# LayerNorm applied by ScalarE instead of VectorE, early statistics for groups 2 and 3 of the first layer, and a new order of steps

## The edit

ScalarE applies a normalisation as one activation per tile, `Identity(rstd * x + shift)` with `shift = -mean * rstd`, and VectorE then multiplies and adds the modulation rows over a whole group. GpSimd computes `shift` with two more small operations for each group. ScalarE also writes the 16-bit high half of h (`high_h`).

```diff
             def rstd_of(name, which=0):      # GpSimd
-                        p = g % 2
+                        p = home(l, g) if name in "xh" else g % 2
                         pool.wait_ge(sem(name + "_mv"), nth(l, g))
+                        O.tensor_tensor(shift[p][:, :], mv[p][:, :, 0], minus1[:, :], ALU.mult).then_inc(sem("pool_chain"), 1)
                         link(O.tensor_tensor(veps[p][:, :], mv[p][:, :, 1], eps[:, which, :], ALU.add))
-                        O.tensor_tensor(rstd[p][:, :], veps[p][:, :], neghalf[:, :], ALU.pow).then_inc(sem(name + "_rstd"), 1)
+                        link(O.tensor_tensor(rstd[p][:, :], veps[p][:, :], neghalf[:, :], ALU.pow))
+                        O.tensor_tensor(shift[p][:, :], shift[p][:, :], rstd[p][:, :], ALU.mult).then_inc(sem(name + "_rstd"), 1)
...
+            def normed(o, src, p):           # ScalarE: x_hat, normalise, x2_hat, z_hat
+                for t in range(TT):
+                    last = S.activation(o[:, t, :], src[:, t, :], ACT.Identity, bias=shift[p][:, t:t + 1], scale=rstd[p][:, t:t + 1])
...
+            def high_h(l, g):                # ScalarE
+                S.activation(hsplit[:, g // 2, in_half(g), 0:D], hn[g % 2][:, :, :], ACT.Copy).then_inc(sem("h2_high"), 1)
...
-            def modulate(l, g, o, scale, shift, done):    # VectorE
-                for t in range(TT):
-                    last = V.scalar_tensor_tensor(out=o[:, t:t + 1, :], in0=X[:, g * TT + t:g * TT + t + 1, :],
-                                                  scalar=mv[p][:, t, 0:1], in1=row(l, g, scale, t),
-                                                  op0=ALU.subtract, op1=ALU.mult)
-                link(last)
-                for t in range(TT):
-                    last = V.scalar_tensor_tensor(out=o[:, t:t + 1, :], in0=o[:, t:t + 1, :], scalar=rstd[p][:, t:t + 1],
-                                                  in1=row(l, g, shift, t), op0=ALU.mult, op1=ALU.add)
+            def modulate(l, g, h, scale, shift, done):
+                h = by_batch(h)
+                link(V.tensor_tensor(h, h, rowg(l, g, scale), ALU.mult))
+                V.tensor_tensor(h, h, rowg(l, g, shift), ALU.add).then_inc(sem(done), 1)
...
-            def normalise(l, g):             # VectorE, four tensor_scalar a group
-                    last = V.tensor_scalar(hn[p][:, t, :], src, mv[p][:, t, 0:1], rstd[p][:, t:t + 1], ALU.subtract, ALU.mult)
```

`add_ffn` of the first layer shrinks in the same way, and `split_h` keeps only its subtraction on VectorE. In the first layer, groups 2 and 3 get their own `st6`, `mv`, `veps`, `rstd` and `shift`, in a part of the weight array that is still free, and their `h_tok` and `hn` lie in the buffer `yg` (`home(l, g)` is g there, and g % 2 in the second layer):

```diff
+        own = 11 * TT
+        st6 += [flat(w1_free, D + n * own, [TT, 6]) for n in range(2)]
+        mv += [flat(w1_free, D + n * own + 6 * TT, [TT, 2]) for n in range(2)]
...
+        h_tok += [yg[:, p, 0, :, :] for p in range(2)]
+        hn += [yg[:, p, 1, :, :] for p in range(2)]
```

`PLAN` is written anew for all steps. `down`, `keep_y`, `turn_x`, `turned_x` and the shared experts' closing steps, which a fixed rule placed before (the down products two units behind the up products), are entries of the list now. What stands ahead of the first gather, cut to the steps that the text speaks of:

```diff
-    x_stats 0 0, x_stats 0 1, x_rstd 0 0, x_rstd 0 1, modulate_tok 0 0, modulate_tok 0 1, h_stats 0 0, ...
-    split_lo 0 to 9 (next_weights 0 to 8 after them), x_rows 0 0, x_rows 0 1, split_lo 10, place 0 0, indices 0 0,
-    x_stats 0 2, gather 0 0 0, x_rstd 0 2, x_stats 0 3, gather 0 0 1, modulate_tok 0 2,
-    x_rstd 0 3, gather 0 0 2, h_stats 0 2, gather 0 0 3, modulate_tok 0 3, h_rstd 0 2, gather 0 0 4,
-    normalise 0 2, h_stats 0 3, gather 0 0 5, turn_hn 0 2, h_rstd 0 3, ...
+    x_stats 0 0, ... normalise 0 0, x_stats 0 2, h_rstd 0 1, x_stats 0 3, x_rstd 0 2, ... x_rstd 0 3, x_hat 0 2,
+    ... x_hat 0 3, ... modulate_tok 0 2, ... modulate_tok 0 3, ... h_stats 0 2, h_rstd 0 2, ... normalise 0 2,
+    ... h_stats 0 3, h_rstd 0 3, ... normalise 0 3, split_lo 0 to 5 (next_weights 0 to 4), x_rows 0 0, x_rows 0 1,
+    split_lo 6, place 0 0, split_lo 7, indices 0 0, gather 0 0 0, next_weights 5 to 7, turn_hn 0 2, gather 0 0 1,
+    turn_hn 0 3, gather 0 0 2, ... gather 0 0 3, ... gather 0 0 4, ...
```

More of the change, by code:

```diff
@@ L361, in build @@
         rstd = [sb(f"rstd{p}", [P, TT]) for p in range(2)]
+        shift = [sb(f"shift{p}", [P, TT]) for p in range(2)]
+        minus1 = sb("minus1", [P, TT])
         hn = [sb(f"hn{p}", [P, TT, D]) for p in range(2)]
@@ L437, in build @@
         h16 = [flat(bufc[p], 3 * T, [T], F16) for p in range(2)]
+        own = 11 * TT
+        st6 += [flat(w1_free, D + n * own, [TT, 6]) for n in range(2)]
+        mv += [flat(w1_free, D + n * own + 6 * TT, [TT, 2]) for n in range(2)]
+        veps += [flat(w1_free, D + n * own + 8 * TT, [TT]) for n in range(2)]
+        rstd += [flat(w1_free, D + n * own + 9 * TT, [TT]) for n in range(2)]
+        shift += [flat(w1_free, D + n * own + 10 * TT, [TT]) for n in range(2)]
+        h_tok += [yg[:, p, 0, :, :] for p in range(2)]
+        hn += [yg[:, p, 1, :, :] for p in range(2)]
         qT = [flat(bufq[p], 0, [T]) for p in range(2)]
@@ L495, in b1, with home @@
             return 4 + w * FC + c
+        def home(l, g):
+            return g if l == 0 else g % 2
         def nth(l, g):
@@ L560, in do, with unit_call @@
                     steps[name](*args)
+            def unit_call(name, u):
+                kind = "_" + units[u][0] if name == "down" else ""
+                do(name + kind, u, *units[u][1:])
             plan = {}
-            for u, place, calls in PLAN:
-                plan[(u, place)] = [(name, *map(int, args)) for name, *args in (c.split() for c in calls.split(", "))]
-            def at(u, place):
-                for call in plan.get((u, place), ()):
-                    do(*call)
-            do("setup")
-            last = len(units)
-            for u in range(min(u for u, _ in plan), max(u for u, _ in plan) + 1):
-                if 0 <= u + 2 < last and units[u + 2][0] == "block" and starts_chunk(units[u + 2][3]):
-                    do("turn_x", *units[u + 2][1:])
-                    do("turned_x", *units[u + 2][1:])
-                at(u, 0)
-                if 0 <= u < last:
+            for u, calls in PLAN:
+                plan[u] = [(name, *map(int, args)) for name, *args in (c.split() for c in calls.split(", "))]
+            do("setup")
+            for u in range(min(plan), max(plan) + 1):
+                if 0 <= u < len(units):
                     do("up_" + units[u][0], u, *units[u][1:])
                     do("gelu_" + units[u][0], u, *units[u][1:])
-                at(u, 1)
-                if 0 <= u - 2 < last:
-                    what = units[u - 2]
-                    do("down_" + what[0], u - 2, *what[1:])
-                    if what[0] == "block" and ends_chunk(what[3]):
-                        do("keep_y", u - 2, *what[1:])
-                    elif what[0] == "shared" and what[2] == NSH * FC - 1:
-                        do("shared_cols", u - 2, what[1])
-                at(u, 2)
-                if 0 <= u - 4 < last and units[u - 4][0] == "shared" and units[u - 4][2] == NSH * FC - 1:
-                    do("shared_turn", units[u - 4][1])
-                    do("shared_add", units[u - 4][1])
-                at(u, 3)
+                for name, *args in plan.get(u, ()):
+                    if name in ("down", "keep_y"):
+                        unit_call(name, *args)
+                    else:
+                        do(name, *args)
             do("finish")
@@ L670, in y_load @@
                         sp.wait_ge(sem(f"y_out{ck % 2}"), y_done(ck))
-                if l == 1 and h == 0:
+                if l == 0 and h == 0:
+                    sp.wait_ge(sem("x_base"), 2 + p + 1)
+                    sp.wait_ge(sem("hn_turned"), 2 + p + 1)
+                elif l == 1 and h == 0:
                     sp.wait_ge(sem("x_ffn"), 2 + p + 1)
@@ L737, in turn_hn @@
             def turn_hn(l, g):
+                n = home(l, g)
                 pe.wait_ge(sem("hn"), nth(l, g))
-                transposes(bank[g % 2][0], lambda t: hn[g % 2][:, t, :], sem("hn_turned"))
+                if n >= 2:
+                    pe.wait_ge(sem("hT"), nth(l, g) - 2)
+                transposes(bank[g % 2][0], lambda t: hn[n][:, t, :], sem("hn_turned"))
             def keys(l, g):
                 pe.wait_ge(sem("hnT"), nth(l, g))
+                if home(l, g) >= 2:
+                    pe.wait_ge(sem("x_at"), 1)
                 mm(bank[g % 2][1][:, :], wk, hnT[g % 2][:, :]).then_inc(sem("k_ready"), 1)
@@ L1014, in split_hi @@
                 if n == NE:
+                    act.wait_ge(sem("hn"), G)
                     act.wait_ge(sem("b2_made"), 1)
@@ L1021, in split_hi, with x_hat, normalise, x2_hat @@
                 S.activation(w1[:, n, 0, :], stage[:, n % STG, :], ACT.Copy, scale=WSCALE).then_inc(sem("w1_hi"), 1)
+            def normed(o, src, p):
+                for t in range(TT):
+                    last = S.activation(o[:, t, :], src[:, t, :], ACT.Identity, bias=shift[p][:, t:t + 1], scale=rstd[p][:, t:t + 1])
+                return last
+            def x_hat(l, g):
+                act.wait_ge(sem("x_rstd"), nth(l, g))
+                if g >= 2:
+                    act.wait_ge(sem("mod_cols"), 1)
+                normed(h_tok[g], X[:, tiles(g), :], g).then_inc(sem("x_hat"), 1)
+            def normalise(l, g):
```

(123 more changed lines are left out.)

## The program it belongs to

```
mod = (silu(c) @ wmod);  sa, ca, ga, sb, cb, gb = mod           # gates kept at |g| >= 0.25
# layer 0
h = layernorm(x) * (1 + ca) + sa
x = x + ga * linear_attention(h)       # normalises h again, keys softmax over tokens, + h
h = layernorm(x) * (1 + cb) + sb
x = x + gb * layernorm_affine(moe(h) + h)                       # top-2 of 8 experts, gelu
# layer 1
h = layernorm(x) * (1 + ca) + sa
x = x + ga * softmax_attention(h)
h = layernorm(x) * (1 + cb) + sb
x = x + gb * (mean of 2 shared experts(h) + moe(h))
# layernorm(x) = (x - mean) / sqrt(var + eps)
```

## The kernel as it stood

| | before |
|---|---|
| median of 3 runs | 426.85 us |
| the profiled execution's own time | 426.73 us |
| its span in the trace | 425.0 us |
| TensorE matmuls busy | 332.3 us (78%) |
| VectorE busy | 254.2 us (60%) |
| ScalarE busy | 204.7 us (48%) |
| GpSimd busy | 225.1 us (53%) |
| mean granted TensorE clock | 0.899 of full |

### Its profile

How to read it: one execution, slowest core, us unless ns; L and a number is a source line. 1 busy time by engine, 2 the same in 40 slices (tenths; PEclk the granted TensorE clock), 3 DMA queues, 4 the chain that set the end, 5 groups by cost and what they waited for, 6 DMA issues and landing times.

```text
span 425.0 us, 9851 instructions
## 1 busy us (share of the span) xinstructions
PE 332.3 (78%) x2994; PEld 274.9 (65%) x2994; DVE 254.2 (60%) x965; ACT 204.7 (48%) x565; POOL 225.1 (53%) x259
## 2 busy tenths in 40 slices
PE   6476410489996919899999888999998988999950
PEld 3145310479995919778997434698997756888830
DVE  3999997977985207954288798434994215121113
ACT  2224311386552514576965346576653543665520
POOL 7210204874877577876046168606376677673440
PEclk9869655699998877999999999999998998999995
DMA  7773166243155115113000511201051145131014
GB/s 235 280 298 97 53 195 189 73 155 100 39 172 150 44 51 145 36 46 48 2 26 32 158 29 33 52 2 40 15 91 51 44 121 131 41 52 30 32 38 148
DMA packets 28112, 37.97 MB, mean 89 GB/s; under 512 B 4520, under 2 KB 17288, under 8 KB 28064
## 3 DMA queue, kind: packets, MB, share of 16 engines
q1 hardware_dynamic: 22176, 25.18, 18.8%
q0 software_dynamic: 5888, 12.16, 12.2%
HBM read 28.08 MB, written 9.25 MB: 88 GB/s over the span
## 4 chain that ended last, share of the span: by engine, by line
PE 46%; POOL 18%; DVE 14%; DMA 10%; issue 8%; ACT 2%; SPq 1%; POOLq 0%; ACTq 0%; DVEq 0%
PE pY L697 17%; PE pA L697 13%; PE pH L697 13%; POOL xrow L1612 8%; POOL ytok L1620 7%; DMA xrow<-xtok,x_at 5%; POOL rstd L1573 3%; DMA xtok<-hrow 2%; PE pT L911 2%; DVE ysb L1498 2%; DVE st L1146 1%; PE pA L701 1%; DMA yg<-ytok 1%; ACT g L1109 1%; DVE hn L1240 1%
## 5 line engine op out<-in xcount | busy, mean ns | idle before, releaser
L1109 ACT ACTIVATE g<-pH,vecs 128x128 f32<-128x128 f32 x368 | 105.1, 372 | 94.3 <-PE pH L697 93.0
L1620 POOL DMA_INDIRECT ytok<-ysb,y_at x92 | 93.3, 1014 | 81.9 <-DVE ysb L1498 58.4
L1612 POOL DMA_INDIRECT xrow<-xtok,x_at x92 | 93.4, 1015 | 63.0 <-issue 25.1
L697 PE MATMUL pY<-w,g 128*128 x736 | 105.6, 288 | 7.4 <-ACT g L1109 3.7
L697 PEld LDWEIGHTS pY<-w,g 128*128 128x128 f32 x736 | 94.5, 198 | 12.9 <-issue 9.2
L697 PE MATMUL pH<-xsT,w 128*128 128x128 f16 x1104 | 82.7, 227 | 0.2 <-ACT g L1109 0.2
L697 PEld LDWEIGHTS pH<-xsT,w 128*128 x1104 | 71.8, 102 | 6.0 <-issue 3.9
L1498 DVE TENSOR_SCALAR ysb<-pY,wt 128x128 f32<-128x128 f32 x92 | 26.3, 343 | 56.3 <-PE pY L697 56.3
L911 PE MATMUL pT<-ident,xrow 128*128 128x128 f16 x184 | 16.5, 234 | 31.5 <-DMA xrow<-xtok,x_at 30.9
L911 PEld LDWEIGHTS pT<-ident,xrow 128*128 128x128 f16 x184 | 12.4, 104 | 35.8 <-DMA xrow<-xtok,x_at 33.5
L1117 ACT ACTIVATE g<-pH,vecs 128x512 f32<-128x512 f32 x32 | 22.0, 688 | 27.1 <-PE pH L697 25.2
(11 more groups left out here) (213 smaller groups left out, 538.3 us busy)
## 6 DMA issues: line engine op xcount, KB each, us to landing
stage<-in_w SPq DMA_DIRECT2D x18, 256.0 KB, 3.1
w<-in_w SPq DMA_DIRECT2D x18, 256.0 KB, 6.7
yg<-ytok SPq DMA_DIRECT2D x16, 256.0 KB, 3.8
rows<-rows_dram SPq DMA_DIRECT2D x2, 1536.0 KB, 8.6
rows<-rows_dram SPq DMA_DIRECT2D x2, 1280.0 KB, 7.3
xtok<-hrow SPq DMA_DIRECT2D x8, 260.0 KB, 6.3
xrow<-xtok,x_at POOLq DMA_INDIRECT x92
ytok<-ysb,y_at POOLq DMA_INDIRECT x92
```

The lines of the kernel that those rows point to most:

```text
L697: return nc.tensor.matmul(o, w, x, start=start, stop=stop)
L1109: last = S.activation(tc(g32[:, u % GR, :], c), tc(pH[u % 2], c), ACT.Gelu, bias=vecs[:, bass.ds(e * FC + b1(l * NE, c), 1)], scale=1.0 / ...
L1612: O.indirect_dma_start(out=xrow[:, ck % 2 * CH + PLACE[i], :], out_offset=None, in_=xtok[l][h], in_offset=bass.IndirectOffsetOnAxis(ap=x_a ...
L1620: O.indirect_dma_start(out=ytok[l][h], out_offset=bass.IndirectOffsetOnAxis(ap=y_at[:, h, i:i + 1], axis=0), in_=ysb[:, ck % 2 * CH + PLAC ...
```

## A guess before measuring

VectorE was taken to bound the time to the first store, GpSimd's gathers the chain behind, then a nearly full TensorE. Gains of 2 + 2 + 5.6, about 10 us, and a later term left at 2 us led to 415 us, range 404 to 428.

## On the chip

The edit cost 2.6% of the run time.

The kernel after takes 437.45 us (median of 10 runs, 433.91 to 438.17), the kernel before 425.81 us beside it (median of 10, 422.37 to 428.70). The ratio is 1.0255 with a 95% interval of 1.0215 to 1.0296. The forecast of 415 us, 404 to 428, was on the wrong side.

The account below looks back on a forecast made before the run.

Parts of the forecast that it names:

- ScalarE's part: In the queue of the gelus, where TensorE was full: some 1.5 us more per normalised group, about 35 us in all.
- freer placing of the down products and less VectorE work: After the early stages: may pay for ScalarE's and GpSimd's extra work, leaving this term at a gain of 2 us.
- The store of the first half would start 2 us earlier: First half's token store: VectorE's savings, against about 10 us of groups 2 and 3 work ahead, start it about 2 us earlier.
- VectorE's saving: Before the first half's store: four modulations, each eight operations of about 348 ns becoming two, save some 5.6 us.
- A quicker store would give another 2 us: First half's token store: with fewer weight loads beside it, it may take less than 9.32 us, counted as 2 us.
- The third chunk would arrive 5.6 us earlier: GpSimd's first eight gathers: four inverse deviations, some 1.4 us each, made beforehand, so the third chunk arrives about 5.6 us earlier.
- An earlier start would be mostly kept: From the third chunk on: TensorE is nearly full with unchanged work, so an earlier start is mostly kept.
- The strongest way to the other side: Full stages: normalisations before gelus starve TensorE, 1 us for some 16 groups, and longer chains delay later stores: 432 us.
- GpSimd's longer chain: On GpSimd: each later inverse deviation takes some 0.6 us more, giving back some of the gain.

## Looking back

### Why the prediction was wrong

The forecast was 415 us, and the kernel took 437.45. The main cause of the outcome is ScalarE's time for a normalised group. Four activations of one tile each keep it busy for 1.65 us, where VectorE's plain normalisation took 1.13 us. They stand in series with the rest of the chain, and in ScalarE's one queue, in front of copies that TensorE waits for. With one activation of 0.825 us over the whole group, everything else unchanged (all four tiles then take the first tile's scale and shift), the kernel took 428.19 us: 1.70 of the 2.55 percentage points came back, and the last half's tokens were stored at 311 us instead of 322 (313 before). Whether the series or the queue costs more is not separated by any run.

The second cause is smaller, and lies in the new list. In the profiled executions, from the last half's store to the end only the router and experts are left, and that took 115.2 us instead of 111.6, and 115.4 with one activation a group: 3.6 and 3.8 us that the normalisation has no part in. The list places the experts' down products later there, and ScalarE's gelus then wait for them, 30.8 us in this stretch where it was 1.0. With the down products two units behind the up products again, and nothing else changed, this last stretch took 110.2 us, and its 372 up products kept TensorE busy for 27.3 us instead of 30.1.

**The step that failed** is the one that priced ScalarE's part: "some 1.5 us more for each normalised group, about 35 us in all", which "freer placing of the down products and less VectorE work may pay for", so that a gain of 2 us was left. The size was near (1.65 us a group in the trace); its effect was not: the four activations in place of one cost about 7 us (1.70% of 425.8), and the placing of the down products cost some 3 us in the last stretch where it was to pay. The forecast treated ScalarE's extra work as load beside the path. The groups' chain is a path of its own: statistics, deviation, activations, modulation, transposes. A modulation that took 2.3 us on one engine takes 1.65 us on ScalarE and then 1.40 us on VectorE. Busy time did leave VectorE (254.2 to 229.0 us), but each group came later. With the normalisation on ScalarE in the old order, and nothing else changed, the kernel took 447.71 us against 425.61, and the delay grew from 3 us at the first store of tokens to 21 us at the last.

Point by point:

- **The store of the first half would start 2 us earlier.** It was issued at 60.8 us instead of 58.8. VectorE's saving was over-priced. The forecast took eight operations of a modulation at their mean of 348 ns and halved that, a saving of 1.4 us. The row's own busy time, 9.1 us for 32, makes the eight 2.3 us, of which half is 1.15; and the two large operations took 1.4 us in place of them, so that 0.9 us was saved, or 3.5 us for four modulations and not 5.6. And the chain ran through GpSimd and ScalarE there, where the early normalisation of group 2 stood in front of the copy that the logits wait for. With one activation a group the store came at 57.3 us, near the forecast.
- **A quicker store would give another 2 us.** It gave nothing. Before, the first gather waited for the store's transfer, though the block indices were ready at 66.2 us. With fewer weight loads beside it the transfer was quicker (4.5 us instead of 9.3), but the indices themselves were only ready at 69.6 us, and the gather started at 69.86 us against 69.47. With one activation a group it started at 66.4 us.
- **The third chunk would arrive 5.6 us earlier**, with four deviations gone from the gathers' queue. Its rows were turned 3.1 us earlier, at 87.11 us against 90.25; with one activation a group at 82.5 us. Meanwhile the first unit's up product started 3.6 us later (83.22 against 79.66), since the attention of groups 2 and 3 was now in front of it on TensorE, at a granted clock of 0.50 of full (1.2 GHz): eight products of values took 1.92 us there and 1.05 us in the kernel before.
- **An earlier start would be mostly kept.** Until 123 us TensorE was in fact ahead, with 642 matmuls against 612 before. By 170 us the lead was gone, 965 and 965 (with one activation a group it was 1017). The third of the four stores of tokens was issued 1.4 us later than before, the last one 8.2 us later, and the program ended 11.8 us later.
- **The strongest way to the other side** named ScalarE's normalisations in front of gelus, 1 us a group, at 432 us. That was near in size. Of its two causes the delayed stores showed, 8.2 us at the last one; that gelus as such starve TensorE was not shown. Slower by over 1% was given 0.13.
- **GpSimd's longer chain**, 0.6 us a group, was a minor term, as priced: without its two operations in the old order the kernel took 444.99 us instead of 447.71, within the measurement's uncertainty.

The order is not innocent either, but it is no simple addend. The new order and buffers with the normalisation left on VectorE took 442.63 us, slower than the whole change: early work of groups 2 and 3 delayed the first store to 66.0 us, and moving normalisations off VectorE bought back some of that. The late down products are no simple addend either. ScalarE's gelus wait for down products for 55.9 us after and 1.0 us before. With the down products moved forward to where they had been in relation to the up products, that wait went and the last stretch got shorter, but the last half's store came 21.7 us later and the kernel took 452.98 us.

What stays open: why down products two units behind cost so much ahead of the last store in the new list, and so whether the 3.8 us behind it could be had back without a loss; how much the early attention in front of the first unit costs; and whether three engines instead of two cost something as such (2.0% remained in the old order with one activation).

The Trainium skill, page "ScalarE: Activation LUTs", section "Rules for kernel authors", sends additions and multiplications to VectorE, and budgets about 0.3 us for each activation with a pointer bias plus 0.83 ns an element. That gives, as an estimate from the page, 0.41 us for one tile and 0.72 us for four in one instruction. The traces show 0.493 and 0.825 us from start to end of one, 20% and 15% above that, but here the scale is a column too and not the bias alone. In a row of four, each small one cost 0.41 us busy. The page "Perfetto Trace Analysis", section "Optimizing Scalar/DVE Operations", gives ScalarE a larger overhead for each instruction on SBUF than VectorE, and says that larger operations can improve throughput where the engine is saturated. These traces agree in direction: 0.41 against 0.28 us busy for the same tile, and half the time for the group with one operation. ScalarE was busy for only 54% of the span here, and the larger operation helped all the same.

### What to carry to other kernels

When work moves to an idler engine, price it by a row with the same source and destination memory and the same shape on that engine, and ask first whether the result is waited for: a chain that crosses engines gets longer even when the busiest engine gets lighter. Scalars that differ from tile to tile force one instruction a tile, and on ScalarE four small activations took 1.65 us where a large one over the same elements took 0.825. Read a group's cost from its busy time: VectorE's modulation was busy for 2.3 us, and the mean of one instruction times their number gives 2.8. A list of steps is fitted to its durations: test it together with the work that it orders, as either half alone here was slower than the whole change. And split the span at an event that all versions have, such as a store, before a suspect is dropped: late down products looked harmless by the total and cost some 3 us in the last stretch.

### What the runs showed that was not expected

- An activation of 128 x 128 from SBUF to SBUF with scale and bias as columns took 493 ns, of 128 x 512 825 ns; the gelu of 128 x 128 out of PSUM, 372 ns. In a row of four, the activations were busy for 1.65 us and the gelus for 1.14 us.
- Down products three units behind instead of two cost 11.8% in the old order (476.73 us), and two behind instead of about three cost a further 15 us in the new one. Neither was foreseen by any theory. Yet behind the last store the later placing is the slower one in both lists: 121.9 us with three behind against 111.6 in the old, 115.2 with about three against 110.2 in the new.
- TensorE's busy time is blind to such losses. Where only experts were left, both kernels show it as full, the first line before, the second after, but with 317 and 290 matmuls in 32 us, and no kind of product is more frequent after than before (up products of a block 133 instead of 150, their down products 95 instead of 96):

```profile
370.00:402.00 32.00, 32.00 (x317) 26.25 (x315) 7.48 (x26) 19.34 (x59) 16.38 (x18) 1.00 0.19 39
```

```profile
380.00:412.00 32.00, 31.86 (x290) 24.90 (x290) 5.50 (x18) 16.23 (x50) 13.82 (x15) 1.00 0.16 33
```
